# A mixture-of-experts block: router columns behind the value weights

**Profile.** The page is one execution under the profiler, slowest core; times in us unless marked ns, Lnnn a source line. Parts: engine busy times, 40 slices in busy tenths (PEclk is TensorE's granted clock), DMA queues, the critical chain, the costliest instruction groups (busy, mean ns, idle before and its releaser), DMA issues. The chain is left out here.

```text
span 4532.1 us, 95313 instructions
## 1 busy us (share of the span) xinstructions
PE 4344.1 (96%) x27420; PEld 2909.1 (64%) x27420; DVE 2919.2 (64%) x5276; ACT 2360.1 (52%) x4767; POOL 2402.9 (53%) x2520
## 2 busy tenths in 40 slices
PE   7999995999999999999999999889999999999888
PEld 5777773455555455555455554379999999999633
DVE  4555557777777777777677777356666666666465
ACT  2222220555555555555555555566666666666411
POOL 2333432788888888887888887811111111111354
PEclk9999995999999999999999999989999999999999
DMA  4555556144332244343243341077777777777797
GB/s 178 185 194 179 177 183 139 44 102 101 92 98 71 67 101 102 94 102 79 59 102 97 94 102 46 31 237 238 233 233 239 232 232 239 234 234 236 242 335 284
DMA packets 365131, 710.25 MB, mean 157 GB/s; under 512 B 37456, under 2 KB 70352, under 8 KB 358480
## 3 DMA queue, kind: packets, MB, share of 16 engines
q1 hardware_dynamic: 292544, 529.74, 39.4%
q0 software_dynamic: 26880, 88.10, 6.0%
q10 hardware_dynamic: 45456, 89.14, 5.2%
HBM read 495.05 MB, written 210.76 MB: 156 GB/s over the span
## 5 line engine op out<-in xcount | busy, mean ns | idle before, releaser
L995 DVE TENSOR_REDUCE attend_piece_max<-attend_s_psum 128x1 f32<-128x512 f32 (+3 forms) x2560 | 1432.7, 603 | 536.6 <-PE attend_s_psum L1083 522.0
L1054 ACT ACTIVATE attend_probsT<-attend_t_psum 128x512 f32<-128x512 f32 (+3 forms) x2560 | 1236.8, 536 | 967.9 <-PE attend_t_psum L1106 927.2
L943 POOL TENSOR_TENSOR attend_prob_sums<-attend_probsT 128x512 f32<-128x512 f32 (+1 forms) x1024 | 1211.3, 1210 | 398.6 <-ACT attend_probsT L1054 397.8
L1083 PE MATMUL attend_s_psum<-attend_operands_k_rows,attend_operands_q_rows 96*128 96x512 f32 (+3 forms) x2560 | 1038.9, 410 | 1.2 <-DVE attend_piece_max L995 1.2
L1106 PE MATMUL attend_t_psum<-attend_operands_q_rows,attend_operands_k_rows 98*128 98x512 f32 (+3 forms) x2560 | 1014.0, 407 | 3.4 <-ACT attend_probsT L1054 3.3
L1250 POOL TENSOR_TENSOR experts_hidden_part<-experts_hidden,experts_hidden_part 128x256 fp32r<-128x256 f32 x288 | 235.3, 817 | 1075.5 <-ACT experts_hidden_part L1292 1075.5
L1228 DVE TENSOR_TENSOR experts_weights_part<-experts_raw,experts_weights_part 128x512 fp32r<-128x512 f32 x876 | 629.7, 751 | 159.0 <-ACT experts_weights_part L1223 141.9
L1106 PEld LDWEIGHTS attend_t_psum<-attend_operands_q_rows,attend_operands_k_rows 98*128 98x128 f32 x2560 | 498.8, 196 | 177.9 <-ACT attend_probsT L1054 105.3
L1116 PE MATMUL attend_o_psum<-attend_probsT,attend_operands_v_blocks 128*32 128x512 f32 (+3 forms) x5120 | 602.9, 543 | 3.4 <-ACT attend_o_sum L1060 3.3
L1083 PEld LDWEIGHTS attend_s_psum<-attend_operands_k_rows,attend_operands_q_rows 96*128 96x128 f32 x2560 | 509.4, 199 | 127.2 <-DVE attend_piece_max L995 71.2
L1223 ACT ACTIVATE experts_weights_part<-experts_raw 128x512 fp32r<-128x512 f32 x876 | 506.0, 618 | 22.3 <-DMA experts_raw<-in_wg 21.2
(11 more groups left out here) (134 smaller groups left out, 4207.5 us busy)
## 6 DMA issues: line engine op xcount, KB each, us to landing
experts_raw<-in_wg SPq DMA_DIRECT2D x73, 1024.0 KB, 5.1
experts_raw<-in_wu SPq DMA_DIRECT2D x73, 1024.0 KB, 5.1
experts_raw<-in_wd SPq DMA_DIRECT2D x73, 1024.0 KB, 6.1
attend_operands_k_rows<-kT_parts SPq DMA_DIRECT2D x48, 1024.0 KB, 14.0
attend_operands_q_rows<-qT_parts SPq DMA_DIRECT2D x192, 256.0 KB, 5.1
experts_x_rows<-sorted_rows SPq DMA_DIRECT2D x73, 512.0 KB, 7.4
expert_rows<-experts_y_rows ACTq DMA_DIRECT2D x72, 512.0 KB, 7.6
qT_parts<-project_rotated_part SPq DMA_DIRECT2D x128, 256.0 KB
```

The lines of the kernel that those rows point to most:

```text
L943: nc.gpsimd.tensor_tensor(dst, first, pt[:, b % PR, 0:w], ALU.add).then_inc(added, 1)
L995: nc.vector.tensor_reduce(mx[:, s, h, t, piece:piece + 1], s_ps[i % SU][:, 0:w], AX, ALU.max).then_inc(s_used, 1)
L1054: nc.scalar.activation(pt[:, i % PR, 0:w], t_ps[i % TR][:, 0:w], ACT.Exp, scale=SCALE)\
L1083: last = nc.tensor.matmul(dst[:, 0:w], qt[c][0:KQ, h, t * P:(t + 1) * P], kt[par][0:KQ, h, piece * CH:piece * CH + w], start=piece < c, st ...
```

**Timings so far.**

- median of 3 runs: 4537.55 us (4533.74 to 4542.46)
- the profiled execution: 4533.78 us
- its span: 4532.1 us
- TensorE (PE) busy: 4344.1 us, 96%
- VectorE (DVE) busy: 2919.2 us, 64%
- ScalarE (ACT) busy: 2360.1 us, 52%
- GpSimd (POOL) busy: 2402.9 us, 53%
- mean granted TensorE clock: 0.98 of full speed
- one chunk of the projection, value products to value products (313.69 to 353.48 us): 39.79 us

**Reference program.**

```python
xn = _layernorm(x, axis=-1)
s = _L0_attn_ref(xn, W_qkv, W_out)              # qkv = einsum('bti,oi->bto', xn, W_qkv), ...
g = _silu(_L0_ffn_ref(xn, router_w, router_b, we_gate, we_up, we_down))
x = x + s * g

# in _L0_ffn_ref
router_logits = x_flat @ router_w + router_b    # 8192 x 512 by 512 x 8
topk_weights, topk_indices = jax.lax.top_k(router_logits, k=2)
```

**Modification.** The router's weights become columns 1536 to 1543 of the projection's weight tiles, behind the value weights. Each value tile now has 520 columns, made in two halves of 260, one in each of the two banks, each half from 12 products; ScalarE copies each half out. The router's own products, the logits' copy with the bias, and their transposes go; VectorE adds the bias, now on all 128 partitions, while it moves the logits from the value rows.

```diff
-        w = [sb(f"w_part{n}", [P, KD, OC], f32r) for n in range(2)]
-        rw = [sb(f"rw_part{n}", [P, KD, E], f32r) for n in range(2)]
-        rb_sb = sb("rb_sb", [E, 1], f32)
+        w = [sb(f"w_part{n}", [P, KD, OC + E], f32r) for n in range(2)]
+        rw = [w[n][:, :, OC:OC + E] for n in range(2)]
+        rb_sb = sb("rb_sb", [P, E], f32)
...
-        v_sb = sb("v_sb", [P, TPC, D], f32)
-        lt = sb("logitsT", [E, 2, CH], f32)
+        v_sb = sb("v_sb", [P, TPC, D + E], f32)
...
+        HALF = (D + E) // 2
...
@@ vector @@
-                            dve.wait_ge(rt_full, 2 * c + 2 + UP)
-                            nc.vector.tensor_copy(logits[:, bass.ds(c * TPC, TPC), :],
-                                                  vp[0][:, 0:TPC * E].rearrange("p (t e) -> p t e", e=E)).then_inc(lg_cp, 1)
+                            dve.wait_ge(v_cp, (c + 1) * 2 * TPC + UP)
+                            bias = rb_sb[:, :].rearrange("p (o e) -> p o e", o=1).to_broadcast([P, TPC, E])
+                            nc.vector.tensor_tensor(logits[:, bass.ds(c * TPC, TPC), :], v_sb[:, :, D:D + E], bias,
+                                                    ALU.add).then_inc(lg_cp, 1)
@@ scalar @@
                     act.wait_ge(v_out, c * 16 + UP)
+                    act.wait_ge(lg_cp, c + UP)
                     for t in range(TPC):
-                        act.wait_ge(v_full, c * TPC + t + 1 + UP)
-                        nc.scalar.activation(v_sb[:, t, :], vp[t % 2][:, :], ACT.Copy).then_inc(v_cp, 1)
+                        for half in range(2):
+                            act.wait_ge(v_full, (c * TPC + t) * 2 + half + 1 + UP)
+                            nc.scalar.activation(v_sb[:, t, half * HALF:(half + 1) * HALF], vp[half][:, 0:HALF],
+                                                 ACT.Copy).then_inc(v_cp, 1)
                         if t == 1:
                             deviation(c + 1, j1)
-                    act.wait_ge(v_cp, (c + 1) * TPC + UP)
-                    act.dma_start(rows(v_d, c), v_sb[:, :, :]).then_inc(v_out, 16)
-                    act.wait_ge(rt_full, 2 * c + 1 + UP)
-                    nc.scalar.activation(lt[:, j % 2, :], vp[0][0:E, :], ACT.Identity, bias=rb_sb[:, 0:1])\
-                        .then_inc(lt_cp, 1)
+                    act.wait_ge(v_cp, (c + 1) * 2 * TPC + UP)
+                    act.dma_start(rows(v_d, c), v_sb[:, :, 0:D]).then_inc(v_out, 16)
@@ tensor @@
-                    pe.wait_ge(lg_cp, c + UP)
-
                     for t in range(TPC):
-
-                        pe.wait_ge(v_cp, c * TPC + max(0, t - 1) + UP)
-                        for m, (k, (a, w2)) in enumerate([(k, p) for k in range(KD) for p in PASSES]):
-                            last = nc.tensor.matmul(vp[t % 2][:, :], xT[n][a][:, k, t * P:(t + 1) * P],
-                                                    w[w2][:, k, 2 * D:3 * D], start=m == 0, stop=m == 3 * KD - 1)
-                        last.then_inc(v_full, 1)
-
-                    pe.wait_ge(v_cp, c * TPC + TPC - 1 + UP)
-                    for m, (k, (a, w2)) in enumerate([(k, p) for k in range(KD) for p in PASSES]):
-                        last = nc.tensor.matmul(vp[0][0:E, :], rw[w2][:, k, :], xT[n][a][:, k, :],
-                                                start=m == 0, stop=m == 3 * KD - 1)
-                    last.then_inc(rt_full, 1)
+                        for half in range(2):
+
+                            pe.wait_ge(v_cp, c * 2 * TPC + max(0, 2 * t + half - 1) + UP)
+                            col = 2 * D + half * HALF
+                            for m, (k, (a, w2)) in enumerate([(k, p) for k in range(KD) for p in PASSES]):
+                                last = nc.tensor.matmul(vp[half][:, 0:HALF], xT[n][a][:, k, t * P:(t + 1) * P],
+                                                        w[w2][:, k, col:col + HALF], start=m == 0,
+                                                        stop=m == 3 * KD - 1)
+                            last.then_inc(v_full, 1)
...
-                            if (r, h) == (0, 1):
-
-                                pe.wait_ge(lt_cp, c + 1 + UP)
-                                pe.sem_inc(passed, 1)
-                                for u in range(TPC):
-                                    last = nc.tensor.transpose(vp[0][:, u * E:(u + 1) * E],
-                                                               lt[:, n, u * P:(u + 1) * P], ident_sb[0:E, 0:E])
-                                last.then_inc(rt_full, 1)
```

More of the change, by code:

```diff
@@ L138, in _ @@
                     act.wait_ge(w_in[k], 16)
-                    nc.scalar.activation(w[0][:, k, :], wraw[:, k, :], ACT.Copy).then_inc(high, 1)
+                    nc.scalar.activation(w[0][:, k, 0:OC], wraw[:, k, :], ACT.Copy).then_inc(high, 1)
             @block.vector
@@ L144, in _ @@
                     dve.wait_ge(high, k + 1)
-                    nc.vector.tensor_tensor(w[1][:, k, :], wraw[:, k, :], w[0][:, k, :].bitcast(f32),
+                    nc.vector.tensor_tensor(w[1][:, k, 0:OC], wraw[:, k, :], w[0][:, k, 0:OC].bitcast(f32),
                                             ALU.subtract).then_inc(low, 1)
                 dve.wait_ge(loaded, 5 * 16)
-                nc.vector.tensor_copy(rw[0][:, :, :], rwraw[:, :, :]).then_inc(rw_high, 1)
+                nc.vector.tensor_copy(rw[0], rwraw[:, :, :]).then_inc(rw_high, 1)
                 dve.wait_ge(rw_high, 1)
-                nc.vector.tensor_tensor(rw[1][:, :, :], rwraw[:, :, :], rw[0][:, :, :].bitcast(f32),
+                nc.vector.tensor_tensor(rw[1], rwraw[:, :, :], rw[0].bitcast(f32),
                                         ALU.subtract).then_inc(rw_low, 1)
@@ L164, in project @@
         rot_p = [sb(f"rotated_part{m}", [P, 2, 2, CH], f32r) for m in range(2)]
-        v_sb = sb("v_sb", [P, TPC, D], f32)
-        lt = sb("logitsT", [E, 2, CH], f32)
+        v_sb = sb("v_sb", [P, TPC, D + E], f32)
         tp = [ps(f"transposed{n}") for n in range(2)]
         qkp = [ps(f"qk_half{n}") for n in range(4)]
-        vp = [ps(f"v_psum{n}") for n in range(2)]
+        vp = [ps(f"v_half{n}") for n in range(2)]
         bn, agg, stdd, rs, normed = sem("bn"), sem("agg"), sem("stdd"), sem("rs"), sem("normed")
@@ L177, in project @@
         tr, t_hi, t_lo = sem("transposes"), sem("xT_high"), sem("xT_low")
-        qk_full, v_full, rt_full = sem("qk_full"), sem("v_full"), sem("router_full")
+        qk_full, v_full = sem("qk_full"), sem("v_full")
         prods, rots, r_hi = sem("products"), sem("rotations"), sem("rot_high")
@@ L181, in project @@
         qk_out = [sem(f"qk_out{n}") for n in range(2)]
-        v_cp, v_out, lt_cp, lg_cp = sem("v_copied"), sem("v_out"), sem("lt_copied"), sem("logits_copied")
+        v_cp, v_out, lg_cp = sem("v_copied"), sem("v_out"), sem("logits_made")
         moved_on = sem("moved_on")
@@ L1514 @@
         "rwT": arr(L0_ffn_router_w),
-        "rb": arr(L0_ffn_router_b).reshape(E, 1),
+        "rb": np.tile(arr(L0_ffn_router_b).reshape(1, E), (P, 1)),
         "wg": arr(L0_ffn_we_gate),
```

**Effect.** New time over old: 1.0054, so slower.

The kernel became slower: 4563.6 us (median of 5 runs, 4560.41 to 4569.8) against 4541.29 us for the kernel before (median of 5, 4533.74 to 4542.5). The ratio is 1.0054, with a 95% interval of 1.0039 to 1.0068. That lies above the forecast range.

The account below looks back on a forecast made before the run. The prediction took TensorE to bound the projection, with a wait for ScalarE in each chunk; 4 us won over 15 chunks plus 2.9 us in the first made 7 us, giving 4530 us, range 4514 to 4546.

Parts of the forecast that it names:

- The router's time would be swallowed by the wait: Projection chunks: the router's 2.8 us goes into TensorE's longer wait for ScalarE's first value copy; only transposes' time is won.
- 96 products of 260 columns would cost little more than 48 of 512: Projection, value products per chunk: 96 halves should take 11.7 us where 48 whole products took 11.4.
- The sum, a gain of 7 us: Projection: 4 us over 15 chunks from the transposes, plus the full 2.9 us in the first chunk, which has no wait.
- 3.5 us in place of 0.98 in 15 chunks: Projection: TensorE's wait per chunk for ScalarE's first value copy, about 3.5 us with half banks, 0.98 before.
- the end of the logits' transposes: Projection: four small transposes leave TensorE, 0.34 us per chunk, less 0.07, won because they lie ahead of the stores.
- the strongest way to slower: Projection: each 3.5 us wait brings about 4 us at half clock; 15 chunks lose 1.8 us each, 27 in all, 4557 us.
- the likeliest case: Whole kernel: time within 0.2% of the kernel before, chance 0.53; the expected time was 4530 us.
- the 8.8 us of the sum: Projection, per chunk: six half tiles behind the wait, up to the query products, take 8.8 us.

Follow-up runs that it names:

- 96 more products: Changed kernel, but each chunk's first value tile's 24 products are made twice into the same two banks before the wait for ScalarE: 4585.12 us, ratio 1.0113.

**Why the prediction was wrong.**

The main cause: TensorE now has two half tiles, not two whole ones, to make ahead of ScalarE's first copy, so its wait for that copy grew in every chunk but the first and took up what the router's products had cost; and in 14 of these 15 chunks the granted clock then fell to half of full speed, 1.2 instead of 2.4 GHz, for part of the value products behind the wait. The half clock cost 23.8 us, where the forecast, 4530 us with a range of 4514 to 4546, had a gain of 7.

- **The router's time would be swallowed by the wait: right.** Before, TensorE made two value tiles (5.76 us) before it needed ScalarE's first copy; after, two half tiles (3.05 us). ScalarE came free at nearly the same point, since it waits for the stores of the rotated rows: its first copy began 6.12 us behind the first value product in a chunk before (353.48 to 359.60) and 6.37 us in one after (324.08 to 330.45). The waits for it grew from 17.9 to 59.2 us, by 41.3; the router's products that left those 15 chunks were worth 15 times 2.78 us, 41.7.
- **96 products of 260 columns would cost little more than 48 of 512: right at the full clock.** In the one chunk without a dip they took 11.80 us to the first query product, its wait taken off; the 48 took 11.46 to the router's first in a chunk before.
- **The sum, a gain of 7 us: right in the projection as long as the clock holds, in part by luck.** With the first 24 products of each chunk widened to 512 columns, and all instructions otherwise the same, all dips but one were gone and the last query product started at 668.9 us, 4.2 us earlier than before the change. The first chunk has no wait and pays some 2.8 us for the wider products: 7.0 us without them. The luck is that two errors cancel. The waits grew by 41.3 us, where the forecast, 3.5 us in place of 0.98 in 15 chunks, makes 37.8; and the end of the logits' transposes gave 0.60 us a chunk (24.58 us from the first query product to the next chunk's value products before, 23.98 after), where it had 0.34. In the time the gain did not show: the kernel with the wider products took 4546.28 us, its kernel before 4539.81.
- **The step that failed: the sum took the products behind the wait at the full clock.** The forecast named the half clock as the strongest way to slower and priced it well, at 27 us, but gave slower only 0.20 and left it out of the likeliest case. A row of the kernel before told of it: in 4 us without products the clock averaged 0.81, and the forecast put a wait of 3.5 us in each chunk. In place of the 8.8 us of the sum, the six halves behind the wait took 10.28 us in the chunk that begins at 324.08. By the timeline's durations the 72 products took 8.92 us in the chunk without a dip and 10.30 to 11.62 in the 14 others.

By rows, the projection lost 41.3 us of wait, 23.8 us of half clock and 5.4 us of slower halves (16 times 0.34), and won 44.5 us of router products (16 times 2.78) and 9.6 us of transposes (16 times 0.60): 16.4 us, where its last query product moved by 17.6. The attention began 20.5 us later, as TensorE then waited 21.0 instead of 17.8 us for the load of an identity; what made that load later was not tried.

That the wait is the cause, and not the narrower products, is shown from both sides. With the old kernel's second tile made to wait for the first tile's copy, the same dip came with 512 columns, and the kernel took 4606.56 us, against 4537.9 for the kernel before beside it: 44.5 us of added wait and 22.9 of half clock. With the wait filled by wider products, 4546.28 us; with the wait shortened to 18.1 us in all by two more banks, 4503.59 us.

The Trainium skill, page "TensorE: Matmul & The Clock Gate", section "HAM oscillation — how this bites in real kernels", tells of a kernel whose products wait for data in every tile and run at half clock after each wait. This case's trace agrees, with 14 of its 15 waits, though the wait here is for a copy out of PSUM.

Not settled: how much of the measured difference, 22.3 us, lies behind the projection. The two profiled executions differ by 36.0 us, 4568.1 against 4532.1, of which 17.6 arose in the projection. The attention's code is unchanged, but it took 2147 us before, 2146 with only the earlier wait in the old kernel, and 2151, 2156, 2161 and 2185 in the four kernels with halves. The longest was that with 96 more products in its program, with 11.2 us in which TensorE waited for nothing that the profile shows. The last stage, unchanged too, took 247.2 us from the first to the last of its products with the output weights before and 253.9 after, but also 252.8 in the old kernel with the earlier wait. Each is one profiled execution; whether the place of the code sets any of this was not tried.

**What to carry to other kernels.**

When work leaves an engine that then waits for another, follow the wait to what ends it: if that did not move, the time goes into the wait. Then ask what TensorE's clock does behind a wait of that length, and put it into the sum wherever a row of the same profile shows the clock falling. Halving a tile in the same number of PSUM banks halves the work that TensorE can do ahead of a late reader; here two more banks turned a ratio of 1.0054 into 0.9918.

**What the runs showed of the hardware.**

- The clock can fall after the wait: in the changed kernel's chunk from 324.08 us it still read 1.00 as the products resumed at 330.88 us, and 0.57 between 332 and 334 us. In the two longest waits, of 5.19 and 5.47 us, it fell before they resumed: it read 0.82 between 120 and 121 us and 0.94 between 287 and 288, with the products back at 121.58 and 288.65. The cost shows as more time between products, 12 in 2 us where 19 start at the full clock, with PE counted as fully busy.
- The length of the wait does not decide alone. Waits of 3.46 us and more brought the half clock in 14 chunks, one of 3.58 us did not; and where the halves went to four banks, a wait of 1.75 us brought one (the 24 products behind it took 4.68 instead of 3.14 us) and one of 2.63 us did not.
- 96 more products in one stage's program went with an attention 29 us longer than that of the changed kernel, though its code is the same; the trace has 11.2 us of waits for "issue" there and four stretches of some 14 us at the half clock. It is one profiled execution, and the cause was not tried.
